# Quarter-row gather on 128 partitions, one load queue without a wait, and a reordered start and end in a gated expert kernel

## The chip, the cores and the metric

The kernel runs on 1 core of one Trainium2 chip. Its metric is the device time of one execution in microseconds. A profiled execution gives a span (first to last instruction) and a time of its own, which is a little longer than the span.

## The reference, cut to what matters

Input x is 32 batches of 32 channels by 256 columns. Each batch picks one of 200 matrices of 32 by 32, and its channels are mixed by it. The 1024 mixed rows (tokens) go through a mixture of 8 experts with top-2 choice, beside a shared expert, and the result is added to x:

```python
w = weights[conditions]                      # (32, 32, 32), conditions: 32 indices
xf = einsum('bct,bcd->bdt', x, w).reshape(1024, 256)
scores = sigmoid(xf @ gate_w.T)              # (1024, 8)
_, sel = top_k(scores + expert_bias, 2)
...                                          # each chosen expert sees xf * its score
h = silu(rin @ w1[e].T) * (rin @ w3[e].T)    # hidden width 128
out_sorted = out_sorted + m * (h @ w2[e].T)
shared = silu(xf @ sw1.T) * (xf @ sw3.T) @ sw2.T
return x + routed + shared
```

## The kernel before, in words

Tokens lie along the free dimension, in eight tiles of 128 and two groups (g) of 512; the 256 columns are two halves (m) of 128 partitions. Each engine runs its own program, written out by hand; semaphores are the only ties between them.

The start. SP's queue sends the index list, the first half of x, waits until the gather has been issued (`gather_started`, L218), and then sends the second half of x, the gate weights, the bias, the shared expert's weights, the routed experts' weights in two transfers and the residual (L215 to L225). GpSimd waits for the index list and issues one indirect DMA (L257) that fetches 32 rows of 4 KB, one matrix for each of 32 partitions. VectorE turns them in blocks of 32x32 (L386). VectorE and ScalarE copy the turned matrices into a block-diagonal tile `cond_diag`, four blocks j for each group (L326, L328, L390, L392). TensorE meanwhile runs `WARM_UP` = 30 matmuls on zeros (L530), and then mixes: 32 matmuls of 128 columns in float32 into four banks out_ps[m][g] (L538).

The middle. Every product is made of float32r parts: a high part (a cast by ScalarE) and a low part (the difference, by VectorE for activations and GpSimd for weights). ScalarE casts the gate weights (L331), then the shared expert's weights (L305, L308), then the four banks of mixed x to xt_hi (L339); VectorE makes xt_lo (L401). TensorE computes the gate logits (L548), then the shared expert's up products (L576) into a_ps and b_ps. Between them the routing runs on VectorE, and the chosen scores are written to `scratch` and read back as one row of 1024 scales per expert (L227, L233). Up and down products (L576, L599) of the experts follow in pairs; out_ps collects the sum and takes the residual (L486). How many pairs run depends on the data; here the shared expert and four routed ones.

The end. The last down step leaves its sums in the order (m=0, g=0), (1, 0), (0, 1), (1, 1) and counts each in `summed`. Before them VectorE makes the last hid_lo (L447), which TensorE needs. ScalarE copies the banks m=0 (L378), VectorE the banks m=1 (L524), and SP stores the four pieces of 256 KB in that order (L249).

Of the kernel before, what the change touches and what calls it, by code (L numbers as in the profile page):

```python
# [28 lines left out]
F32 = mybir.dt.float32  # L29
# [13 lines left out]
PER_TILE = P // CH  # L43
GROUPS = 2
# [6 lines left out]
WCOLS = W13 + DIM  # L51
PAIRS = EXPERTS // 2
KEY_BASE = float(2 ** 23)
HBUFS = 4
WARM_UP = 30


def adaln_ffn_kernel(nc, x, index, cond_w, bias, gate, weights, residual, scratch, out):
    with ExitStack() as ctx:
# [11 lines left out]
        index_sb = sb("index_sb", [BATCH, 1], I32)  # L71
        cond_rows = sb("cond_rows", [BATCH, CH, CH])
        cond_turned = sb("cond_turned", [CH, CH, BATCH])
        cond_diag = sb("cond_diag", [P, TILES, P])
        gate_in = sb("gate_in", [P, KT, EXPERTS])
# [5 lines left out]
        bias_sb = sb("bias_sb", [P, EXPERTS])  # L81
        w_in = sb("w_in", [P, EXPERTS + 1, WCOLS])
# [52 lines left out]
        gate_loaded = sem("gate_loaded")  # L135
        shared_loaded = sem("shared_loaded")
        routed_loaded = sem("routed_loaded")
        residual_loaded = sem("residual_loaded")
        gather_started = sem("gather_started")
# [29 lines left out]
        first_scale_loaded = sem("first_scale_loaded")  # L169
# [37 lines left out]
        turned = cond_turned[:].rearrange("c d (i j) -> c i d j", j=PER_TILE)  # L207

        def diag_block(g, j):

            return cond_diag[j * CH:(j + 1) * CH, g * GTILES:(g + 1) * GTILES, j * CH:(j + 1) * CH]

        @block.sync
        def _(sp):
            sp.dma_start(index_sb[:], index).then_inc(index_loaded, 16)  # L215
            sp.dma_start(x_in[:, 0:GTILES, :], x[:, 0:GTILES, :]).then_inc(x_loaded[0], 16)

            sp.wait_ge(gather_started, 1)  # L218
            sp.dma_start(x_in[:, GTILES:TILES, :], x[:, GTILES:TILES, :]).then_inc(x_loaded[1], 16)
            sp.dma_start(gate_in[:], gate).then_inc(gate_loaded, 16)  # L220
            sp.dma_start(bias_sb[:], bias.partition_broadcast(P)).then_inc(gate_loaded, 16)
            sp.dma_start(w_in[:, 0, :], weights[:, 0, :]).then_inc(shared_loaded, 16)
            for e in (1, 1 + PAIRS):
# [7 lines left out]
            def load_scale(turn, cell, loaded):  # L231
                e = expert_of(sp, turn)
                sp.dma_start(scale[:, cell, :], rows[bass.ds(e, 1), :].to_broadcast([P, TOKENS])).then_inc(loaded, 16)  # L233

            sp.wait_ge(scale_written, 16)
            load_scale(1, 0, first_scale_loaded)
            load_scale(2, 1, scale_loaded)
            running = pairs_to_run(sp)

            def load_scales(i):  # L240
                sp.wait_ge(scale_loaded, i * 32 - 16)
                for turn in (i * 2 + 1, i * 2 + 2):
                    load_scale(turn, turn - 1, scale_loaded)

            further_pairs(sp, running, load_scales)
            for g in range(GROUPS):
                for m in range(KT):
                    sp.wait_ge(result_ready[m], g + 1)
                    sp.dma_start(out[:, m, g * GT:(g + 1) * GT],  # L249
                                 result[:, m, g * GT:(g + 1) * GT]).then_inc(out_stored, 16)  # L250
            sp.wait_ge(out_stored, 16 * GROUPS * KT)

        @block.gpsimd
        def _(pool):

            pool.wait_ge(index_loaded, 16)
            pool.indirect_dma_start(  # L257
                out=cond_rows[:].rearrange("b c d -> b (c d)"), out_offset=None,
                in_=cond_w, in_offset=bass.IndirectOffsetOnAxis(ap=index_sb[:].bitcast(U32), axis=0),
                engine_sem=gather_started,  # L260
# [12 lines left out]
            def w13_low(turn, slot, source):  # L273
                for which in range(2):
                    pool.wait_ge(w13_hi_ready, turn * 2 + which + 1)
                    part = slice(which * W1, (which + 1) * W1)
                    pool.tensor_tensor(w13_lo[slot][:, part], w_in[:, source, part], w13_hi[slot][:, part].bitcast(F32),  # L277
                                       ALU.subtract).then_inc(w13_lo_ready, 1)

            def w2_low(turn, slot, source):  # L280
                pool.wait_ge(w2_hi_ready, turn + 1)
                pool.tensor_tensor(w2_lo[slot][:], w_in[:, source, W13:WCOLS], w2_hi[slot][:].bitcast(F32),  # L282
                                   ALU.subtract).then_inc(w2_lo_ready, 1)

            def pair(turn):

                first, then, next_ = (expert_of(pool, turn + k) for k in range(3))
                w13_low(turn + 1, 0, bass.ds(then + 1, 1))
                w2_low(turn, 1, bass.ds(first + 1, 1))
                w13_low(turn + 2, 1, bass.ds(next_ + 1, 1))  # L290
                w2_low(turn + 1, 0, bass.ds(then + 1, 1))

            w13_low(0, 0, 0)
            w2_low(0, 0, 0)
            w13_low(1, 1, bass.ds(expert_of(pool, 1) + 1, 1))
# [5 lines left out]
        def _(act):  # L301
            def w13_high(slot, source):
                for which in range(2):
                    part = slice(which * W1, (which + 1) * W1)
                    act.copy(w13_hi[slot][:, part], w_in[:, source, part]).then_inc(w13_hi_ready, 1)  # L305

            def w2_high(slot, source):
                act.copy(w2_hi[slot][:], w_in[:, source, W13:WCOLS]).then_inc(w2_hi_ready, 1)  # L308
# [10 lines left out]


# [5 lines left out]
            act.copy(diag_block(0, 3), turned[:, 0:GTILES, :, 3]).then_inc(diag_ready[0], 1)  # L326
            for j in (2, 3):
                act.copy(diag_block(1, j), turned[:, GTILES:TILES, :, j]).then_inc(diag_ready[1], 1)  # L328
            act.wait_ge(gate_loaded, 32)
            act.wait_ge(gate_zeroed, 1)  # L330
            act.copy(gate_split[:, :, 0:EXPERTS], gate_in[:]).then_inc(gate_hi_ready, 1)  # L331
            act.wait_ge(shared_loaded, 16)
            w13_high(0, 0)
            w2_high(0, 0)

            for g in range(GROUPS):
                for m in range(KT):
                    act.wait_ge(mixed_ready, g * KT + m + 1)
                    act.copy(xt_hi[:, m, g * GT:(g + 1) * GT], out_ps[m][g][:]).then_inc(xt_hi_ready, 1)  # L339
# [12 lines left out]
            w13_high(1, bass.ds(expert_of(act, 1) + 1, 1))  # L352
# [3 lines left out]
            def pair(turn):  # L356
# [5 lines left out]
                w13_high(0, bass.ds(then + 1, 1))  # L362
                high_step(n, 2)
                w2_high(1, bass.ds(first + 1, 1))
# [3 lines left out]
                w13_high(1, bass.ds(next_ + 1, 1))  # L368
                high_step(n + 2, 4)
                w2_high(0, bass.ds(then + 1, 1))  # L370
# [5 lines left out]
            for g in range(GROUPS):  # L376
                act.wait_ge(summed, running * 8 + (2 * g + 1))
                act.copy(result[:, 0, g * GT:(g + 1) * GT], out_ps[0][g][:]).then_inc(result_ready[0], 1)  # L378

        @block.vector  # L380
        def _(dve):
            dve.memset(warm[:], 0.0).then_inc(warm_zeroed, 1)  # L382
            dve.memset(cond_diag[:], 0.0).then_inc(diag_zeroed, 1)
# [5 lines left out]
            for j in (0, 1, 2):  # L389
                dve.tensor_copy(diag_block(0, j), turned[:, 0:GTILES, :, j]).then_inc(diag_ready[0], 1)  # L390
            for j in (0, 1):
                dve.tensor_copy(diag_block(1, j), turned[:, GTILES:TILES, :, j]).then_inc(diag_ready[1], 1)  # L392
            dve.wait_ge(gate_hi_ready, 1)
            dve.tensor_tensor(gate_split[:, :, EXPERTS:2 * EXPERTS], gate_in[:],
                              gate_split[:, :, 0:EXPERTS].bitcast(F32), ALU.subtract).then_inc(gate_lo_ready, 1)
            dve.wait_ge(constants_ready, 5)
            dve.tensor_scalar(falling[:], falling_i[:], KEY_BASE, None, ALU.add).then_inc(ordering, 1)
            for g in range(GROUPS):
                for m in range(KT):
                    dve.wait_ge(xt_hi_ready, g * KT + m + 1)  # L400
                    dve.tensor_tensor(xt_lo[:, m, g * GT:(g + 1) * GT], out_ps[m][g][:],  # L401
                                      xt_hi[:, m, g * GT:(g + 1) * GT].bitcast(F32),
                                      ALU.subtract).then_inc(xt_lo_ready, 1)
# [4 lines left out]
            def then(instruction, done=None):  # L408
# [13 lines left out]
                                   bias_sb[:].rearrange("p (o e) -> p o e", o=1).to_broadcast(grid), ALU.add))  # L422
# [88 lines left out]
            def pair(i):  # L511
                for n in range(i * 4 + 2, i * 4 + 6):
                    if n == 2:
                        dve.wait_ge(first_scale_loaded, 16)
# [7 lines left out]
            for g in range(GROUPS):  # L522
                dve.wait_ge(summed, running * 8 + (2 * g + 2))
                dve.tensor_copy(result[:, 1, g * GT:(g + 1) * GT], out_ps[1][g][:]).then_inc(result_ready[1], 1)  # L524
# [172 lines left out]
```

## Time and profile before

| | us |
|---|---|
| median of 3 runs (65.0 to 65.25) | 65.17 |
| the profiled execution, its own time | 64.68 |
| its span | 62.9 |
| TensorE busy | 57.1 |
| VectorE busy | 40.4 |
| ScalarE busy | 26.6 |
| GpSimd busy | 15.8 |

The mean granted TensorE clock is 0.997 of full speed. Busy times are sums over a span whose stages have different limits; the busy time of TensorE contains the matmuls on zeros. The span begins with about 10 us of loading and preparing and ends with about 3 us of storing. PE is TensorE's matmul side, PEld its weight load, DVE VectorE, ACT ScalarE, POOL GpSimd, and SPq the queue of SP.

### The profile page before, as it was taken

How to read it: one execution, taken by the hardware profiler on the slowest of the kernel's cores; microseconds unless marked ns; L12 is line 12 of the kernel's file. 1: busy time of each engine (PE TensorE's matmuls, PEld its weight loads, DVE VectorE, ACT ScalarE, POOL GpSimd, SP SyncE). 2: the span in 40 equal slices, each digit the busy share in tenths (PEclk: the TensorE clock that was granted, in tenths of full speed). 3: DMA queues.
4: the chain of work that ended last, by engine and by line, in shares of the span. 5: the costliest groups of instructions: out<-in, count | busy, mean ns of one | idle time of the engine just before them, and what ended most of it. 6: DMA issues, size and time to landing. Idle time of an engine off the chain costs nothing.

```text
span 62.9 us, 905 instructions
## 1 busy us (share of the span) xinstructions
PE 57.1 (91%) x261; PEld 42.3 (67%) x261; DVE 40.4 (64%) x83; ACT 26.6 (42%) x53; POOL 15.8 (25%) x29
## 2 busy tenths in 40 slices
PE   2999995999999999999999999999999999999600
PEld 0334435997688575888887788887888888887200
DVE  3500498285059795945999999869397584886500
ACT  5400019966357248000881647137641265407300
POOL 1370000930000005300393066400940038400000
PEclk9999999999999999999999999999999999999998
DMA  0478799999980000388209740000000000000592
GB/s 0 115 258 289 138 412 414 430 414 446 396 360 16 0 8 13 94 245 211 117 16 274 195 193 0 0 0 0 10 5 0 0 0 10 0 0 0 224 361 82
DMA packets 2486, 9.03 MB, mean 144 GB/s; under 512 B 592, under 2 KB 656, under 8 KB 2096
## 3 DMA queue, kind: packets, MB, share of 16 engines
q1 hardware_dynamic: 2432, 8.83, 39.2%
q0 software_dynamic: 48, 0.13, 0.9%
q8 instruction: 3, 0.05, 0.3%
q14 instruction: 3, 0.02, 0.1%
HBM read 7.88 MB, written 1.08 MB: 142 GB/s over the span
## 4 chain that ended last, share of the span: by engine, by line
PE 78%; DMA 10%; DVE 5%; issue 1%
PE a_ps L576 23%; PE out_ps L599 22%; PE b_ps L576 22%; DMA cond_rows<-cond_w,index_sb 7%; PE out_ps L538 6%; DVE cond_turned L386 3%; DMA index_sb<-index 3%; PE a_ps L548 1%; PE b_ps L548 1%; DVE cond_diag L390 1%; DVE result L524 1%; PE out_ps L610 1%; PE out_ps L620 0%; PE out_ps L625 0%
## 5 line engine op out<-in xcount | busy, mean ns | idle before, releaser
L277 POOL TENSOR_TENSOR w_lo<-w_in,w_hi 128x256 fp32r<-128x256 f32 x12 | 9.7, 829 | 34.8 <-ACT w_hi L305 34.8
L318 ACT CAST hid_hi<-hidden 128x512 fp32r<-128x512 f32 x10 | 6.2, 621 | 10.3 <-DVE hidden L503 8.8
L530 PE MATMUL a_ps<-warm 128*128 128x512 bf16 x30 | 8.2, 442 | 1.2 <-DVE warm L382 1.2
L447 DVE TENSOR_TENSOR hid_lo<-hidden,hid_hi 128x512 fp32r<-128x512 f32 x10 | 7.9, 793 | 2.1 <-ACT hid_hi L318 2.1
L313 ACT ACTIVATE silu<-sa 128x512 f32<-128x512 f32 x8 | 5.1, 633 | 9.7 <-DVE sa L496 9.7
L496 DVE TENSOR_TENSOR sa<-a_ps,scale 128x512 f32<-128x512 f32 x8 | 5.5, 686 | 4.8 <-PE a_ps L576 3.2
L576 PE MATMUL a_ps<-xt_hi,w_hi 128*128 128x512 f32 x20 | 8.0, 398 | 0.1
L576 PE MATMUL b_ps<-xt_hi,w_hi 128*128 128x512 f32 x20 | 7.9, 397 | 0.0
L599 PE MATMUL out_ps<-hid_hi,w_hi 128*128 128x512 f32 x20 | 7.9, 396 | 0.0
L599 PE MATMUL out_ps<-hid_hi,w_lo 128*128 128x512 f32 x20 | 7.9, 396 | 0.0
L576 PE MATMUL b_ps<-xt_lo,w_hi 128*128 128x512 f32 x20 | 7.9, 395 | 0.0
L576 PE MATMUL a_ps<-xt_lo,w_hi 128*128 128x512 f32 x20 | 7.8, 392 | 0.0
L530 PEld LDWEIGHTS a_ps<-warm 128*128 128x128 bf16 x30 | 3.3, 112 | 5.7 <-issue 2.1
L503 DVE TENSOR_TENSOR hidden<-silu,sb 128x512 f32<-128x512 f32 x8 | 6.3, 782 | 0.8
L599 PE MATMUL out_ps<-hid_lo,w_hi 128*128 128x512 f32 x20 | 6.7, 400 | 0.0
L576 PE MATMUL a_ps<-xt_hi,w_lo 128*128 128x512 f32 x20 | 6.5, 398 | 0.0
L576 PE MATMUL b_ps<-xt_hi,w_lo 128*128 128x512 f32 x20 | 6.2, 391 | 0.0
L500 DVE TENSOR_TENSOR sb<-b_ps,scale 128x512 f32<-128x512 f32 x8 | 5.5, 683 | 0.1
L386 DVE STREAM_TRANSPOSE cond_turned<-cond_rows 32x1024 f32<-32x1024 f32 x1 | 1.9, 1947 | 4.7 <-DMA cond_rows<-cond_w,index_sb 4.7
L576 PEld LDWEIGHTS a_ps<-xt_hi,w_hi 128*128 128x128 f32 x20 | 3.8, 188 | 1.4 <-issue 0.5
L305 ACT CAST w_hi<-w_in 128x256 fp32r (+1 forms) x12 | 4.2, 398 | 1.0 <-DVE order L470 1.0
L282 POOL TENSOR_TENSOR w_lo<-w_in,w_hi 128x256 fp32r<-128x256 f32 x5 | 4.2, 847 | 1.3 <-ACT w_hi L308 1.1
(80 smaller groups left out, 74.6 us busy)
## 6 DMA issues: line engine op xcount, KB each, us to landing
w_in<-weights SPq DMA_DIRECT2D x2, 1536.0 KB, 8.7
scale<-scratch SPq DMA_DIRECT2D x4, 512.0 KB, 4.7
x_in<-x SPq DMA_DIRECT2D x2, 512.0 KB, 4.0
residual_sb<-residual SPq DMA_DIRECT2D x1, 1024.0 KB, 12.2
out<-result SPq DMA_DIRECT2D x4, 256.0 KB, 2.5
w_in<-weights SPq DMA_DIRECT2D x1, 384.0 KB, 4.1
scratch<-chosen_t SPq DMA_DIRECT2D x1, 32.0 KB, 1.8
index_sb<-index SPq DMA_DIRECT2D x1, 0.1 KB, 1.6
```

The costliest lines, as they stand in the source:

```text
L277: pool.tensor_tensor(w13_lo[slot][:, part], w_in[:, source, part], w13_hi[slot][:, part].bitcast(F32), ALU.subtract).then_inc(w13_lo_ready, 1)
L282: pool.tensor_tensor(w2_lo[slot][:], w_in[:, source, W13:WCOLS], w2_hi[slot][:].bitcast(F32), ALU.subtract).then_inc(w2_lo_ready, 1)
L305: act.copy(w13_hi[slot][:, part], w_in[:, source, part]).then_inc(w13_hi_ready, 1)
L313: act.activation(silu[k % 2][:], sa[k % 2][:], ACT.Silu).then_inc(silu_ready, 1)
L318: act.copy(hid_hi[k % HBUFS][:], hidden[k % 2][:]).then_inc(hid_hi_ready, 1)
L447: dve.tensor_tensor(hid_lo[k % HBUFS][:], hidden[k % 2][:], hid_hi[k % HBUFS][:].bitcast(F32), ALU.subtract).then_inc(hid_lo_ready, 1)
L496: dve.tensor_tensor(sa[k % 2][:], a_ps[k % 2][:], span, ALU.mult).then_inc(sa_ready, 1)
L500: dve.tensor_tensor(sbb[k % 2][:], b_ps[k % 2][:], span, ALU.mult).then_inc(sb_ready, 1)
L503: dve.tensor_tensor(hidden[k % 2][:], silu[k % 2][:], sbb[k % 2][:], ALU.mult).then_inc(hidden_ready, 1)
L530: pe.matmul(a_ps[0][:], warm[:, 0:P], warm[:], start=True, stop=True)
L576: last = pe.matmul(bank[:], wv[slot][:, col:col + HID], xv[:, m, g * GT:(g + 1) * GT], start=(i == 0), stop=(i == len(passes) - 1))
L599: last = pe.matmul(out_ps[m][g][:], wv[slot][:, m * P:(m + 1) * P], hv[k % HBUFS][:], start=first and i in (0, 2), stop=final and hv is hi ...
```

## The change

- The gather fetches 128 rows of 1 KB, four for each batch: the host lays the matrices out as 4 x 200 rows of 8 by 32, gives the index list four times over (128 values), and GpSimd adds 200 times the quarter number. That number comes from an iota on GpSimd and two operations on VectorE.
- The transpose is 128x256 in place of 32x1024. Of the copies into the diagonal tile VectorE makes blocks 0 and 1 and ScalarE blocks 2 and 3, in both groups.
- The shared expert's weights, the gate weights and the bias are one tile `first_in`, loaded by one DMA. SP no longer waits for the gather: index, both halves of x, the first weights, the routed weights and the residual are sent one behind the other.
- 13 warm-up matmuls in place of 30.
- ScalarE takes xt_hi of the mixed banks ahead of weight casts, VectorE takes xt_lo(0, 0) ahead of the gate's low part.
- The leading expert's scales are loaded in two DMAs, one for each group.
- At the end VectorE copies the banks m=0 and ScalarE the banks m=1; ScalarE copies the last one in two halves. SP stores four pieces, ScalarE's own queue the last half.

```diff
-WARM_UP = 30
+WARM_UP = 13
...
+        index_sb = sb("index_sb", [P, 1], I32)
+        quarter = sb("quarter", [P, 1], I32)
+        row_sb = sb("row_sb", [P, 1], I32)
+        cond_rows = sb("cond_rows", [P, QROWS * CH])
+        cond_turned = sb("cond_turned", [P, QROWS * CH])
...
             sp.dma_start(x_in[:, 0:GTILES, :], x[:, 0:GTILES, :]).then_inc(x_loaded[0], 16)
-
-            sp.wait_ge(gather_started, 1)
             sp.dma_start(x_in[:, GTILES:TILES, :], x[:, GTILES:TILES, :]).then_inc(x_loaded[1], 16)
-            sp.dma_start(gate_in[:], gate).then_inc(gate_loaded, 16)
-            sp.dma_start(bias_sb[:], bias.partition_broadcast(P)).then_inc(gate_loaded, 16)
-            sp.dma_start(w_in[:, 0, :], weights[:, 0, :]).then_inc(shared_loaded, 16)
-            for e in (1, 1 + PAIRS):
+            sp.dma_start(first_in[:], first).then_inc(first_loaded, 16)
+            for e in (0, PAIRS):
...
+            leading, runner_up = expert_of(sp, 1), expert_of(sp, 2)
             sp.wait_ge(scale_written, 16)
-            load_scale(1, 0, first_scale_loaded)
-            load_scale(2, 1, scale_loaded)
+            for g, part in enumerate((FIRST_GROUP, SECOND_GROUP)):
+                load_scale(leading, 0, part, first_scale_loaded[g])
+            load_scale(runner_up, 1, slice(0, TOKENS), scale_loaded)
...
+            for m, i, part in ((0, 1, FIRST_GROUP), (1, 1, FIRST_GROUP), (0, 2, SECOND_GROUP), (1, 2, LAST[0])):
+                sp.wait_ge(result_ready[m], i)
+                sp.dma_start(out[:, m, part], result[:, m, part]).then_inc(out_stored, 16)
...
+            pool.iota(quarter[:], pattern=[[0, 1]], base=0, channel_multiplier=1).then_inc(quarter_ready, 1)
             pool.wait_ge(index_loaded, 16)
+            pool.wait_ge(quarter_ready, 3)
+            pool.tensor_tensor(row_sb[:], index_sb[:], quarter[:], ALU.add).then_inc(row_ready, 1)
+            pool.wait_ge(row_ready, 1)
             pool.indirect_dma_start(
+                out=cond_rows[:], out_offset=None,
+                in_=cond_w, in_offset=bass.IndirectOffsetOnAxis(ap=row_sb[:].bitcast(U32), axis=0),
...
+            mixed_high(0, 0)
+            act.wait_ge(first_loaded, 16)
             act.wait_ge(gate_zeroed, 1)
+            act.copy(gate_split[:, :, 0:EXPERTS], gate_in).then_inc(gate_hi_ready, 1)
+            mixed_high(0, 1)
+            w13_high_half(0, first_in, 0)
+            mixed_high(1, 0)
+            mixed_high(1, 1)
+            w13_high_half(0, first_in, 1)
+            w2_high(0, first_in)
...
+            act.wait_ge(summed, running * 8 + 2)
+            act.copy(result[:, 1, FIRST_GROUP], out_ps[1][0][:]).then_inc(result_ready[1], 1)
+            act.wait_ge(summed, running * 8 + 4)
+            for part in LAST:
+                act.copy(result[:, 1, part], out_ps[1][1][:, part.start - GT:part.stop - GT]).then_inc(result_ready[1], 1)
+            act.wait_ge(result_ready[1], 3)
+            act.dma_start(out[:, 1, LAST[1]], result[:, 1, LAST[1]]).then_inc(out_stored, 16)
...
+            dve.tensor_scalar(quarter[:], quarter[:], QUARTERS - 1, None, ALU.bitwise_and).then_inc(quarter_ready, 1)
+            dve.wait_ge(quarter_ready, 2)
+            dve.tensor_scalar(quarter[:], quarter[:], float(STATES), None, ALU.mult).then_inc(quarter_ready, 1)
...
-            dve.transpose(cond_turned[:], cond_rows[:].rearrange("b c d -> b d c")).then_inc(cond_turned_ready, 1)
+            dve.transpose(cond_turned[:], cond_rows[:]).then_inc(cond_turned_ready, 1)
...
+            for g, part in enumerate((FIRST_GROUP, SECOND_GROUP)):
+                dve.wait_ge(summed, running * 8 + (2 * g + 1))
+                dve.tensor_copy(result[:, 0, part], out_ps[0][g][:]).then_inc(result_ready[0], 1)
```

## Rows read from the trace of the kernel before

**Rows 1.** Page, part 1: busy us, share of the span, instructions.
```profile
PE 57.1 (91%) x261; PEld 42.3 (67%) x261; DVE 40.4 (64%) x83; ACT 26.6 (42%) x53; POOL 15.8 (25%) x29
```

**Rows 2.** Chain that ended last, in order: start us, us, what.
```profile
0.75 1.59 DMA index_sb<-index
...
2.62 4.52 DMA cond_rows<-cond_w,index_sb
...
10.13 3.81 PE out_ps L538 x32
...
54.95 4.23 PE out_ps L599 x18
...
59.20 0.69 DVE result L524
```

**Rows 3.** Timeline of SP's queue, 0 to 11: start us, us, what.
```profile
0.75 0.41 SPq L215 DMA_DIRECT2D index_sb<-index  x1
...
3.64 0.33 SPq L219 DMA_DIRECT2D x_in<-x  x1
```

**Rows 4.** Timeline of GpSimd and VectorE, 0 to 11.
```profile
2.62 0.99 POOL L257 DMA_INDIRECT cond_rows<-cond_w,index_sb  x1 [2.17 <-DMA index_sb<-index]
...
3.84 0.12 POOL L264 MEMSET eights<- 128x1 f32 x1
...
1.30 0.91 DVE L383 MEMSET cond_diag<- 128x1024 f32 x1 [0.16 <-issue]
2.22 0.27 DVE L384 MEMSET gate_split<- 128x256 f32 x1
7.17 1.95 DVE L386 STREAM_TRANSPOSE cond_turned<-cond_rows 32x1024 f32<-32x1024 f32 x1 [4.68 <-DMA cond_rows<-cond_w,index_sb]
```

**Rows 5.** The same timeline: VectorE's and ScalarE's copies into the diagonal tile.
```profile
9.15 0.83 DVE L390 COPY cond_diag<-cond_turned 32x128 f32<-32x128 f32 x3
...
9.64 0.83 ACT L328 COPY cond_diag<-cond_turned 32x128 f32<-32x128 f32 x2
```

**Rows 6.** Windows of the head: us, busy by engine, then PEclk, DMA share, GB/s.
```profile
4.20:4.70 0.50, 0.50 (x3) 0.21 (x2) 0.00 (x0) 0.00 (x0) 0.25 (x2) 1.00 0.60 131
...
8.20:9.20 1.00, 1.00 (x6) 0.37 (x4) 0.97 (x2) 0.00 (x0) 0.00 (x0) 1.00 1.14 445
```

**Rows 7.** Windows again: warm-up, the long stretch, and the idle end.
```profile
1.20:4.60 3.40, 3.40 (x9) 1.28 (x10) 1.18 (x2) 1.03 (x2) 1.78 (x8) 1.00 0.51 164
4.70:9.50 4.80, 4.72 (x22) 1.96 (x20) 2.27 (x3) 0.29 (x1) 0.00 (x0) 1.00 0.88 275
...
14.00:59.20 45.20, 45.06 (x199) 35.21 (x197) 33.13 (x70) 20.95 (x41) 11.75 (x14) 1.00 0.27 95
...
59.20:62.40 3.20, 0.00 (x0) 0.00 (x0) 0.69 (x1) 0.11 (x1) 0.00 (x0) 1.00 0.79 281
62.50:62.90 0.40, 0.00 (x0) 0.00 (x0) 0.00 (x0) 0.00 (x0) 0.00 (x0) 0.50 0.00 0
```

**Rows 8.** Timeline of the middle: the first gate pass, GpSimd's subtraction, the first scales.
```profile
13.70 0.48 PE L548 MATMUL a_ps<-xt_hi,gate_split 128*128 128x512 f32 x1
...
11.09 1.41 POOL L277 TENSOR_TENSOR w_lo<-w_in,w_hi 128x256 fp32r<-128x256 f32 x2 [6.64 <-ACT w_hi L305]
...
29.66 0.68 DVE L500 TENSOR_TENSOR sb<-b_ps,scale 128x512 f32<-128x512 f32 x1
...
30.97 0.19 PEld L576 LDWEIGHTS a_ps<-xt_hi,w_hi 128*128 128x128 f32 x1
```

**Rows 9.** Timeline and windows of the end: VectorE, SP, the stores.
```profile
57.16 0.69 DVE L447 TENSOR_TENSOR hid_lo<-hidden,hid_hi 128x512 fp32r<-128x512 f32 x1 [0.69 <-ACT hid_hi L318]
...
57.94 2.30 SPq L249 DMA_DIRECT2D out<-result  x4
...
58.70:59.20 0.50, 0.46 (x2) 0.02 (x1) 0.00 (x1) 0.47 (x1) 0.00 (x0) 1.00 0.79 299
59.20:61.70 2.50, 0.00 (x0) 0.00 (x0) 0.69 (x1) 0.11 (x1) 0.00 (x0) 1.00 1.00 357
```

More of the change, by code:

```diff
@@ L43 @@
 PER_TILE = P // CH
+QUARTERS = 4
+STATES = 200
+QROWS = CH // QUARTERS
 GROUPS = 2
@@ L51 @@
 WCOLS = W13 + DIM
+GATE_AT = WCOLS
+BIAS_AT = GATE_AT + KT * 8
+FIRST = BIAS_AT + 8
 PAIRS = EXPERTS // 2
@@ L54, with adaln_ffn_kernel @@
 HBUFS = 4
-WARM_UP = 30
-def adaln_ffn_kernel(nc, x, index, cond_w, bias, gate, weights, residual, scratch, out):
+WARM_UP = 13
+FIRST_GROUP, SECOND_GROUP = slice(0, GT), slice(GT, TOKENS)
+LAST = (slice(GT, GT + GT // 2), slice(GT + GT // 2, TOKENS))
+def adaln_ffn_kernel(nc, x, index, cond_w, first, weights, residual, scratch, out):
     with ExitStack() as ctx:
@@ L168, in adaln_ffn_kernel @@
         scale_loaded = sem("scale_loaded")
-        first_scale_loaded = sem("first_scale_loaded")
+        first_scale_loaded = [sem(f"first_scale_loaded{g}") for g in range(GROUPS)]
         ab_ready = sem("ab_ready")
@@ L287, in pair @@
                 first, then, next_ = (expert_of(pool, turn + k) for k in range(3))
[L288 to L295, printed above, removed]
+                w13_low(turn + 1, 0, routed_in(then))
+                w2_low(turn, 1, routed_in(first))
+                w13_low(turn + 2, 1, routed_in(next_))
+                w2_low(turn + 1, 0, routed_in(then))
+            w13_low(0, 0, first_in)
+            w2_low(0, 0, first_in)
+            w13_low(1, 1, routed_in(expert_of(pool, 1)))
             running = pairs_to_run(pool)
@@ L301, in _, with w13_high_half @@
         def _(act):
+            def w13_high_half(slot, source, which):
+                part = slice(which * W1, (which + 1) * W1)
+                act.copy(w13_hi[slot][:, part], source[:, part]).then_inc(w13_hi_ready, 1)
             def w13_high(slot, source):
                 for which in range(2):
-                    part = slice(which * W1, (which + 1) * W1)
-                    act.copy(w13_hi[slot][:, part], w_in[:, source, part]).then_inc(w13_hi_ready, 1)
+                    w13_high_half(slot, source, which)
             def w2_high(slot, source):
-                act.copy(w2_hi[slot][:], w_in[:, source, W13:WCOLS]).then_inc(w2_hi_ready, 1)
+                act.copy(w2_hi[slot][:], source[:, W13:WCOLS]).then_inc(w2_hi_ready, 1)
             def silu_step(n, k):
@@ L325, in _, with mixed_high @@
             act.wait_ge(cond_turned_ready, 1)
[L326 to L329, printed above, removed]
-            act.wait_ge(gate_zeroed, 1)
[L331 to L339, printed above, removed]
+            for g in range(GROUPS):
+                for j in (2, 3):
+                    act.copy(diag_block(g, j), turned_block(g, j)).then_inc(diag_ready[g], 1)
+            def mixed_high(g, m):
+                act.wait_ge(mixed_ready, g * KT + m + 1)
+                act.copy(xt_hi[:, m, g * GT:(g + 1) * GT], out_ps[m][g][:]).then_inc(xt_hi_ready, 1)
+            mixed_high(0, 0)
+            act.wait_ge(first_loaded, 16)
+            act.wait_ge(gate_zeroed, 1)
+            act.copy(gate_split[:, :, 0:EXPERTS], gate_in).then_inc(gate_hi_ready, 1)
[5 more added lines that the diff above has]
+            w2_high(0, first_in)
             for g in range(GROUPS):
@@ L361, in pair @@
                 silu_step(n, 2)
-                w13_high(0, bass.ds(then + 1, 1))
+                w13_high(0, routed_in(then))
                 high_step(n, 2)
-                w2_high(1, bass.ds(first + 1, 1))
+                w2_high(1, routed_in(first))
                 silu_step(n + 1, 3)
@@ L678 @@
     gate = np.asarray(L0_ffn_gate_w).T.reshape(KT, P, EXPERTS).transpose(1, 0, 2)
+    bias = np.tile(np.asarray(L0_ffn_expert_bias).reshape(1, EXPERTS), (P, 1))
+    first = np.concatenate([weights[:, 0], gate.reshape(P, KT * EXPERTS), bias], axis=1)
+    index = np.asarray(itok_B_1_198).reshape(TILES, PER_TILE).T
+    index = np.repeat(index.reshape(BATCH, 1), QUARTERS, axis=0)
+    cond_w = np.asarray(L0_cond_weights).transpose(0, 2, 1).reshape(STATES, QROWS, QUARTERS, CH).transpose(2, 0, 1, 3)
     arrays = {
         "x": x_tiles,
-        "index": np.asarray(itok_B_1_198).reshape(BATCH, 1),
-        "cond_w": np.asarray(L0_cond_weights).reshape(-1, CH * CH),
-        "bias": np.asarray(L0_ffn_expert_bias),
-        "gate": gate,
-        "weights": weights,
+        "index": index,
+        "cond_w": cond_w.reshape(-1, QROWS * CH),
+        "first": first,
+        "weights": weights[:, 1:],
         "residual": residual,
```

94 lines of the change are left out of this document (43 added, 51 removed).

## The prediction

> **What bounds the kernel now.** I read the page's busy shares first: TensorE is busy 57.1 of 62.9 us [rows 1]. That includes 8.22 us of warm-up matmuls, so a share says little; the chain of waits says which part is work. In the chain [rows 2] the reader is to see two halves. Up to 10.13 us it holds no matmul: the index list lands at 2.34, the gather runs from 2.62 to 7.14, VectorE transposes for 1.95 [rows 4], then copies diagonal blocks. From 10.13 on it is TensorE alone, to 59.17, and one windows row says how tightly: 45.06 busy of 45.20 us from 14.00 to 59.20 [rows 7]. The last copy ends at 59.89 and the span at 62.9: 3 us are the stores. So time can come from three places: the head before 10.13, the stores, or less work on TensorE. The diff leaves the matmuls after the warm-up as they are. I therefore cost the head and the tail and look between them only for new waits.
>
> The profiled execution took 64.68 us, 1.8 more than its span, and the runs' median is 65.17. I sum differences against the profiled execution and add the sum to the median.
>
> **Index and row number.** The index list becomes 128 rows of 4 bytes in place of 32. Its issue to landing is now 1.59 us [rows 2]. An issue of 128 rows holds SP no longer than one of 32 (0.41 for the list, 0.33 for half of x, [rows 3]); the landing can be later. Bounds: 0, and +0.6 if the time above an issue (1.2 us) grows by half. I take +0.20, nearer the first, by SP's equal issues. Then GpSimd adds the quarter's offset. No such add is in the trace: GpSimd's smallest 128x1 operation is the 0.12 us memset, and its first 128x256 subtraction is 0.7 [rows 4, 8]. Between 0.1 and 0.7 I take 0.15, by the 128x1 row, and 0.05 for the wait on its own semaphore: +0.20. The iota and VectorE's two operations on it run before 2.3 us, in front of the zeroing of the diagonal tile (0.91 from 1.30, [rows 4]); each costs about 0.12, by the same memset. That zeroing has over 4 us to spare before the transpose ends, so they cost nothing; only without that cover would they cost their 0.36.
>
> **The gather.** Its issue takes 0.99 for 32 rows. Bounds for 128: 0 more, and 3 us more if it is all per row. SP's equal issues speak for the low end: +0.10. From the end of the issue (3.61) to the landing are 3.53 us [rows 2, 4]. The index list, a small transfer on free queues, is through in 1.59 with its issue, and 128 KB at 357 GB/s [rows 9] are another 0.37. So about 1.6 us of the 3.53 are waiting, beside x's second half (issued at 3.64) and for whichever engine is last. No row splits them. But soon after the issue, in 4.20 to 4.70, the engines are busy for 0.60 only [rows 6], with the gather open for two more microseconds: it is late on some engines, not short of bandwidth. The change gives each of 16 engines eight rows of 1 KB over 128 partitions in place of two of 4 KB into 32, which evens the work. It also removes SP's wait for the gather, so x, the first weights and all other weights stand in the queue beside it. Bounds of the 3.53: down to 2.0 (1.59 + 0.37) if nothing waits; up to about 6.5 if all of x and the first weights pass first and weight rows come in between. I take 2.9, somewhat nearer the low end since that row is the stronger sign: -0.60. Index, add, issue and transfer together: 0.20 + 0.20 + 0.10 - 0.60 = **-0.10**; the gather lands near 7.04.
>
> **Transpose and diagonal blocks.** The transpose becomes 128x256 in place of 32x1024. Its time is 1947 ns for 1024 elements per partition [rows 4]. Bounds: 0.49 if the time goes with the elements of a partition, 1.95 if with all elements. The zeroing of 128x1024 in 0.91 and of 128x256 in 0.27 [rows 4] shows an engine that pays by elements per partition, so 0.52: **-1.43**. VectorE's three copies (0.83, [rows 5]) become two, and ScalarE's one for the first group becomes two. ScalarE starts 0.06 later and takes 0.83 for two [rows 5], so the four blocks are there 0.05 later, now by ScalarE: **+0.05**. The strides differ, the 128 elements are the same.
>
> **Mixing to the last matmul.** Mixing would start at 10.13 - 0.10 - 1.43 + 0.05 = 8.65. The warm-up has 13 matmuls: eight at 0.43 us (the nine started in 1.20 to 4.60) and five at 0.21 (22 in 4.80 us, [rows 7]) end at about 5.7, so it is out of the way; at 30 it would run to 9.42 and cost 0.8 of what was won. (The granted clock reads 1.00 in both stretches; 512 columns in 0.43 and in 0.21 us are its levels of 1.2 and 2.4 GHz.) TensorE then stands idle for 2.9 us where it now stands for 0.7. After its last matmul (59.16) the granted clock still reads 1.00 from 59.20 to 62.40 and 0.50 from 62.50 on [rows 7], so 3.2 us of idleness were survived once: I cost this at 0. The Trainium skill, TensorE: Matmul & The Clock Gate, section Why this matters for your kernels, advises against idle gaps of TensorE between bursts, as they bring the half-rate clock back. By that rule the sum would take in the 1.70 of the first rival below and come to 66.0; by the row of the end it stays. The first weights and the x ahead of them are 1.45 MB, 4.0 us at about 360 GB/s from 2.4 on (right behind the index list), and are there by 7.0, well before ScalarE wants them (8.65 + 0.95 for a bank, + 0.6 for an eviction). Putting evictions first and weight casts after wins nothing: now TensorE's first gate pass begins at 13.70 [rows 8], before the last mixing matmul has drained (13.94, [rows 2]). What the reordering delays is the second weight half and w2, cast 0.8 us later against mixing and then subtracted by GpSimd for 0.7 each. The low part of the second half would be there 5.8 us after mixing starts, needed only after 7.8. ScalarE's logit copies queue behind those casts: about 5.4 against 4.8 us after mixing starts for the first, while the second still waits for its matmul at 5.95, the one the routing needs. So 0. The leading expert's scales in two DMAs: now VectorE finishes the product that TensorE asks for at L638 (29.66 + 0.68) at 30.34, while TensorE gets there at 30.97 [rows 8]. Halves land no later, SP issues one DMA more (0.34), nobody on the path waits: 0. Without that cover 0.34 would count.
>
> **The tail.** Today ScalarE, idle by then, evicts out_ps0, SP issues its store at 57.94, and all four stores run as one stream: 357 GB/s and a DMA share of 1.00 through 59.20 to 61.70, and 299 already in 58.70 to 59.20 [rows 9]. One megabyte from 58.8 is over at 61.9: the stream's start sets its end. The diff swaps the engines. VectorE now has out_ps0, but until 57.85 it is busy with hid_lo, which TensorE needs first. Its copy runs 57.88 to 58.57, and SP's list has this store first, so the stream begins at 58.60 in place of 57.94; ScalarE's piece, ready at 58.38, waits behind it. **+0.65**. Bounds: +0.80 if rows of 1 KB in the last pieces are slow, and -0.35 if the last piece decides, which is half as big and issued by ScalarE at about 60.0 where SP's last went out at 59.9. The share of 1.00 over 2.5 us speaks for the first.
>
> Sum: -0.10 - 1.43 + 0.05 + 0.65 = **-0.83**. 65.17 - 0.83 = **64.3 us**.
>
> **The rivals.**
>
> *The clock falls in the new gap* (ends slower). For it: 13 warm-up matmuls in place of 30, and an idle stretch four times as long, right in front of work that is all on the path. Against it: the idle end of the trace above. In the warm-up TensorE worked 3.4 us at the low level before it sped up [rows 7]; repeated here, 3.4 us would be spent on what takes 1.70 at the high one: +1.70, thus 66.0. It decides once the clock is down by the time mixing starts. The advice of TensorE: Matmul & The Clock Gate in the Trainium skill, weighed above, is this rival.
>
> *The gather sinks behind the weights.* With no wait in SP's queue its 12 KB weight rows start near 6.4 us, each 0.44 us on one of 16 engines at 445 GB/s [rows 6]. If half of an engine's eight gathered rows each meet one: +1.8, thus 66.1. For it: the gather took 3.53 us beside far less traffic. Against: it should be nearly through by then, and while the engines carry x they have room.
>
> *The stream of stores is not what ends.* Then -0.35 for the tail in place of +0.65: -1.83, thus 63.3. A gather that lands at its lower bound (-0.9 more) gives nearly the same time.
>
> *The head gains, and nothing comes out.* Issue and landing of the finer gather eat 0.8 more than I took: 65.1.
>
> **How the numbers follow.** Forecast 0.47 (its own range 63.6 to 65.0), fast tail or gather 0.13, clock 0.17, sunk gather 0.15, no change 0.08. What a measurement here can tell from no change is 0.5%, 0.33 us: below 64.84 is faster, above 65.50 slower. Faster: 0.37 + 0.13 + 0.02 + 0.02 + 0.01 = 0.55. Same: 0.09 + 0 + 0.03 + 0.04 + 0.06 = 0.22. Slower: 0.01 + 0 + 0.12 + 0.09 + 0.01 = 0.23. The range is 63.1 to 66.3: it holds the forecast, the fast case and the single failures, and leaves out two at once.
>
> **What would show it.** In the chain: gather landing at 6.4 to 7.7; transpose near 0.52; mixing starting near 8.65; TensorE unbroken after it and 49.0 us from the start of mixing to its end; SP's first store 1.3 us after the first final sum instead of 0.6. A mixing stage longer than 3.81 us means the clock. A gather after 8 means the queue. The forecast is wrong if TensorE's work after mixing is stretched, or if the stores' stream starts late without the end moving.

## The result and the profile after

The changed kernel takes 69.66 us (median of 4 runs, 69.32 to 70.27) against 65.21 before (65.00 to 65.36): 1.070 times as long, 95% interval 1.065 to 1.075. The forecast was 64.3 with a range of 63.1 to 66.3. The profiled execution took 69.57 us, its span is 67.7. The ratios with an interval, here and below, leave out executions more than 1.5% above the fastest of their kernel; where such executions bear on the argument, the text gives their times.

The chain that ended last of the changed kernel (start us, us, what), beside [rows 2]:

```profile
0.75 2.07 DMA index_sb<-index
...
2.90 0.20 POOL row_sb L276
...
3.38 7.33 DMA cond_rows<-cond_w,row_sb
...
10.73 0.46 DVE cond_turned L420
...
12.02 6.02 PE out_ps L576 x32
...
59.03 4.23 PE out_ps L637 x18
63.26 0.02 issue
63.28 0.65 ACT result L406 x2
```

The reader is to see four differences, which give the whole of the 4.8 us between the two spans; the medians lie 4.5 apart (TensorE's work from the end of mixing, 18.04, to 63.26 takes 45.2 us as before):

| | before | after | difference |
|---|---|---|---|
| start to gather landed | 7.14 | 10.71 | +3.57 |
| transpose and diagonal copies | 2.99 | 1.31 | -1.68 |
| mixing | 3.81 | 6.02 | +2.21 |
| last matmul's end to the end of the span | 3.7 | 4.4 | +0.7 |
| sum, and the spans' difference | | | +4.8 |

The slices of the page show where the clock was low, and windows of the same trace give the place (us, busy by engine, then PEclk, DMA share, GB/s):

```profile
PE   2999000899999999999999999999999999999300
...
PEclk9999995555999999999999999999999999999999
```

```profile
6.80:9.80 3.00, 0.00 (x0) 0.00 (x0) 0.00 (x0) 0.00 (x0) 0.00 (x0) 1.00 1.00 379
9.90:12.00 2.10, 0.00 (x0) 0.01 (x1) 1.15 (x5) 0.68 (x3) 0.00 (x0) 0.50 0.99 404
12.00:16.60 4.60, 4.58 (x21) 4.60 (x22) 1.27 (x5) 2.07 (x6) 0.00 (x0) 0.50 1.00 424
16.70:18.00 1.30, 1.30 (x13) 1.30 (x13) 0.61 (x2) 0.59 (x1) 0.72 (x1) 1.00 0.61 258
```

TensorE ends its warm-up at 6.74 and is idle to 12.02. From 9.90 the granted clock reads 0.50 and stays there until mixing has run for 4.6 us: 21 matmuls fall into those 4.60 and 13 into the 1.30 after them (one that crosses a bound is counted in both windows). The stores begin later against the last matmul: SP's first goes out at 62.57, 0.7 before the end of TensorE's work, where before it was 1.2 ([rows 9], 57.94 against 59.18).

```profile
62.57 1.83 SPq L267 DMA_DIRECT2D out<-result  x4
```

### The profile page after: what moved, and what is told of

The parts are those of the page before. It is cut to its first block, busy times and chain, and to the rows that moved or that the text cites. A ratio compares the mean times of both kernels' runs of the same rounds, so it can differ in the third digit from the quotient of the medians.

```text
span 67.7 us, 878 instructions
## 1 busy us (share of the span) xinstructions
PE 56.7 (84%) x244; PEld 43.2 (64%) x244; DVE 38.9 (57%) x84; ACT 26.6 (39%) x55; POOL 16.7 (25%) x31
## 4 chain that ended last, share of the span: by engine, by line
PE 76%; DMA 14%; ACT 2%; issue 1%; DVE 1%; POOL 0%; ACTq 0%
PE a_ps L614 21%; PE out_ps L637 21%; PE b_ps L614 21%; DMA cond_rows<-cond_w,row_sb 11%; PE out_ps L576 9%; DMA index_sb<-index 3%; PE a_ps L586 1%; PE b_ps L586 1%; ACT result L406 1%; PE out_ps L648 1%; ACT cond_diag L349 1%; DVE cond_turned L420 1%; PE out_ps L658 0%; POOL row_sb L276 0%; PE out_ps L663 0%
## 5 line engine op out<-in xcount | busy, mean ns | idle before, releaser
L297 POOL TENSOR_TENSOR w_lo<-w_in,w_hi 128x256 fp32r<-128x256 f32 x10 | 8.6, 885 | 24.3 <-ACT w_hi L324 24.3
L576 PE MATMUL out_ps<-cond_diag,x_in 128*128 128x128 f32 x32 | 6.0, 375 | 5.3 <-ACT cond_diag L349 5.3
L576 PEld LDWEIGHTS out_ps<-cond_diag,x_in 128*128 128x128 f32 x32 | 5.9, 287 | 6.0 <-issue 6.0
L568 PE MATMUL a_ps<-warm 128*128 128x512 bf16 x13 | 5.5, 618 | 1.2 <-DVE warm L412 1.2
L431 DVE TENSOR_TENSOR xt_lo<-out_ps,xt_hi 128x512 fp32r<-128x512 f32 x4 | 2.8, 692 | 4.2 <-ACT xt_hi L353 4.2
L349 ACT COPY cond_diag<-cond_turned 32x128 f32<-32x128 f32 x4 | 1.2, 292 | 9.1 <-DVE cond_turned L420 9.0
```

The source lines that it names most:

```text
L297: pool.tensor_tensor(w13_lo[slot][:, part], source[:, part], w13_hi[slot][:, part].bitcast(F32), ALU.subtract).then_inc(w13_lo_ready, 1)
L568: pe.matmul(a_ps[0][:], warm[:, 0:P], warm[:], start=True, stop=True)
L576: last = pe.matmul(out_ps[m][g][:, i * P:(i + 1) * P], x_in[:, t, m * P:(m + 1) * P], cond_diag[:, t, :], start=True, stop=True)
```

## Theories

Q: the gather is late because of SP's transfers, which now stand ahead of it and beside it. Rival R: 128 small rows are slow in themselves. C: the low clock comes from TensorE's idle gap. Rival: mixing is slow through the new layout or the transfers beside it. T: the end of the store stream is set by its start. Rival: by its last piece.

## The experiments

**One wait put back.**

```diff
             sp.dma_start(x_in[:, 0:GTILES, :], x[:, 0:GTILES, :]).then_inc(x_loaded[0], 16)
+            sp.wait_ge(gather_started, 1)
             sp.dma_start(x_in[:, GTILES:TILES, :], x[:, GTILES:TILES, :]).then_inc(x_loaded[1], 16)
...
+                engine_sem=gather_started,
```

> The changed kernel with one wait put back: SP sends the index list and the first half of x, then waits until the gather is issued, then the rest. If the gather is late because of what SP has queued ahead of it, it lands near 7.9 (it took 3.53 us after its issue in the kernel before, here from 4.5 at the latest), mixing starts near 9.2, TensorE's idle gap shrinks from 5.3 to 2.5 us, and the time falls by 2.8 us or, if the clock then holds, by 5.0: 66.9 or 64.7. If the finer gather itself is slow (128 rows of 1 KB), it still lands 6.2 us after its issue and the time stays at 69.6.

Measured: 63.23 us (62.94 to 63.27), 0.969 of the kernel before, interval 0.965 to 0.973. Its chain:

```profile
0.75 2.04 DMA index_sb<-index
...
3.35 3.31 DMA cond_rows<-cond_w,row_sb
...
6.68 0.46 DVE cond_turned L423
...
7.97 3.81 PE out_ps L579 x32
```

The gather needs 3.31 from issue to landing in place of 7.33, and mixing starts 1.2 earlier than the expectation had it. It is also 1.2 less than the old gather took beside nearly the same transfers (4.52, [rows 2]; 4.92 and 5.04 in two other traces of that start). R falls: the fine gather is the faster one. One line in SP's list was worth 6.4 us: 4.05 of them are the gather's landing (6.66 against 10.71), 2.2 the clock, which now holds.

**The same question in the old kernel**: only its wait (L218) removed.

> The kernel before without SP's wait for the gather, the gather itself unchanged (32 rows of 4 KB). If SP's queue delays it, it lands about 2.7 us later than 7.14, near 9.8, and the time rises by 2.7 us to 67.9; the clock holds, as 30 warm-up matmuls end at 9.4 and the gap is about 3.3. If the gather's shape is the cause, it lands as before and the time stays at 65.2.

Measured: 66.75 us (median of 5; three of them 66.55 to 66.75), 1.023 times before, interval 1.018 to 1.027. The other two took 67.62 and 70.60. The trace is that of 67.62; its chain shows:

```profile
2.64 7.37 DMA cond_rows<-cond_w,index_sb
...
12.94 3.81 PE out_ps L537 x32
```

Q holds for 32 rows of 4 KB too: 7.37 us in place of 4.52 in this trace. The typical loss, 1.7 us, is smaller than in this execution, and less than the 2.7 expected; how late the gather was in the typical ones no trace shows. In this execution the clock holds with 30 warm-up matmuls although TensorE was idle for 3.6 us, as its windows show; in the one of 70.60 us the mean granted clock was 0.95, so it did not hold there.

```profile
9.30:12.90 3.60, 0.03 (x1) 0.00 (x0) 2.74 (x5) 0.83 (x3) 0.00 (x0) 1.00 1.02 434
12.90:16.80 3.90, 3.87 (x33) 3.87 (x34) 2.34 (x7) 3.17 (x9) 2.10 (x3) 1.00 0.98 417
```

**What is ahead, what is beside.** The wait behind the first weights:

```diff
             sp.dma_start(first_in[:], first).then_inc(first_loaded, 16)
+            sp.wait_ge(gather_started, 1)
             for e in (0, PAIRS):
```

> The changed kernel with SP's wait for the gather's issue put behind the first weights: x and the first weights stand ahead of the gather (as changed), only the routed weights and the residual come after it. If the gather waits for what was queued ahead of it, its rows still start only when the first weights are through (near 7.7), and it lands near 9.5, about 1 us earlier than in the changed kernel because no long weight rows come in between; the clock still falls and the time is 68.6. If the routed weights beside it are what delays it, it lands near 7 and the time is about 63.5 to 64.

```profile
3.36 4.91 DMA cond_rows<-cond_w,row_sb
```

The gather lands at 8.26. That is 1.6 us later than with only half of x ahead, with x's second half and the first weights ahead of it, and 2.4 earlier than in the changed kernel, where SP does not hold back the routed weights and the residual either. Neither expectation had it; both parts count. (Time 64.66 in the one of four executions that kept the clock, 66.4 to 67.7 in the others.)

Then the order of the queues itself, with the routed weights sent ahead and x's second half, the first weights and the residual behind the wait:

```diff
+            for e in (0, PAIRS):
+                sp.dma_start(w_in[:, e:e + PAIRS, :], weights[:, e:e + PAIRS, :]).then_inc(routed_loaded, 16)
+            sp.wait_ge(gather_started, 1)
             sp.dma_start(x_in[:, GTILES:TILES, :], x[:, GTILES:TILES, :]).then_inc(x_loaded[1], 16)
```

> The changed kernel with the routed weights (3 MB in rows of 12 KB) sent right behind the first half of x, ahead of the gather; the second half of x, the first weights and the residual wait for its issue. If a queue ahead is served in strict order, the gather's rows start when the weights are through, near 11.5, and it lands after 12. If the engines take turns, its rows start within about 1.5 us of the end of its issue (4.5) and it lands near 8.

```profile
3.35 7.27 DMA cond_rows<-cond_w,row_sb
```

It lands at 10.62 (one execution, 69.75 us), between both. The packets in the trace say how: the first of the gather's 32 packets starts at 7.8 us, 3.4 after the end of its issue, when about 1.8 MB of SP's transfers had started, and the last ends at 9.8. In the kernel with one wait put back the first starts 0.7 after the end of the issue. The later of the two weight transfers landed only after 13 us (11.7 after its issue), so part of the queue was passed; but a gather that took its turn at once would have landed far earlier. The Trainium skill, DMA: Bandwidth & Descriptors, section Queues, rings and completion order, says that an engine takes turns between the queues it has work for. By that alone the gather would have been out by about 8 (the estimate in the expectation). The traces decide: the gather waits first for much of what is queued, and then shares. Why it waits is not settled.

And nothing but the index list ahead (SP's wait in front of the first half of x):

> The changed kernel with SP's wait for the gather's issue directly behind the index list, so that even the first half of x comes after it. If the first half of x delays the gather, it lands before 6.2 in place of 6.65; if not, near 6.65. Either way x is issued at 4.5 in place of 1.2 and lands near 8.3, so mixing starts near 8.4 in place of 8.0 and the time is 63.6 against 63.2.

Measured: 65.71 us (65.54 to 66.76, 4 executions), the kernel before 65.18 beside it. Chain:

```profile
3.35 1.13 DMA cond_rows<-cond_w,row_sb
...
4.49 4.21 DMA x_in<-x
...
8.75 5.54 PE out_ps L579 x32
```

The copies into the diagonal tile start at 7.22, exactly as with the first half of x ahead, so that half costs the gather nothing. Mixing now waits for x until 8.75 (+0.8), and it takes 5.54 in place of 3.81 (+1.7); together they are the 2.5 us above 63.2. I had left the second out. Its windows show that the clock fell when mixing was already running, behind an idle gap of 1.9 us:

```profile
6.90:8.70 1.80, 0.00 (x0) 0.00 (x0) 1.24 (x6) 1.17 (x4) 0.00 (x0) 1.00 0.85 287
8.80:10.00 1.20, 1.20 (x11) 1.20 (x12) 0.00 (x0) 0.06 (x1) 0.00 (x0) 1.00 1.02 372
10.10:13.40 3.30, 3.30 (x17) 3.24 (x16) 1.47 (x3) 1.59 (x5) 0.25 (x1) 0.50 1.03 402
```

**The clock.** `WARM_UP = 13` set to 30 in the changed kernel:

> The changed kernel with 30 warm-up matmuls in place of 13. If the low clock comes from TensorE's idle gap of 5.3 us, the gap becomes 2.6 us or less, mixing takes 3.8 instead of 6.0, and the time falls by 2.2 us to 67.4, with the gather as late as before. If mixing is slow for another reason (the new order in the diagonal tile, transfers beside it), it stays at 6.0 and the time at 69.6.

```profile
3.35 7.09 DMA cond_rows<-cond_w,row_sb
...
11.76 3.81 PE out_ps L576 x32
```

Measured: 67.23 us, 2.4 below the changed kernel; three of the four executions took 66.96 to 67.29, the fourth 69.77 with a mean granted clock of 0.97. The gather is as late as before, mixing is back at 3.81. The rival of C falls: same layout, same transfers. The run makes the warm-up longer and the gap behind it shorter (1.8 us) at once, so it does not separate the two; that the gap matters with 13 matmuls too is shown by the wait put back, where it shrinks from 5.3 to 1.1 us and the clock holds in all four executions.

The other way round, 30 set to 13 in the kernel before:

> The kernel before with 13 warm-up matmuls, nothing else changed. Its gap becomes 10.1 - 5.7 = 4.4 us. If such a gap lowers the clock, mixing takes 5.5 to 6.3 instead of 3.8 and the time rises by 1.7 to 2.5, to 67. If the low clock in the changed kernel needed more than the gap, the time stays at 65.1, as mixing does not start later or earlier.

Measured: 67.62 us (66.57 to 68.19), 1.032 times before, interval 1.023 to 1.041. Windows of its trace:

```profile
5.70:9.00 3.30, 0.63 (x3) 0.10 (x1) 1.43 (x1) 0.00 (x0) 0.00 (x0) 1.00 0.86 252
9.10:10.40 1.30, 0.00 (x0) 0.00 (x0) 1.17 (x5) 0.80 (x2) 0.00 (x0) 0.50 1.08 442
10.50:15.80 5.30, 5.30 (x25) 5.30 (x26) 2.00 (x6) 2.62 (x7) 2.10 (x3) 0.50 1.00 424
```

One number alone costs the old kernel 2.5 us (67.62 against 65.14 beside it), with the gather in time; all four executions have a mean granted clock below 0.98. The profiled one, at 68.2 the longest, has an idle gap of 4.15 us. The Trainium skill, TensorE: Matmul & The Clock Gate, section Why this matters for your kernels, advises against such gaps; these rows agree, those of the 30 warm-up matmuls with 3.6 us of idleness do not.

**The end.** The old evictions and stores in the changed kernel:

```diff
-            act.wait_ge(summed, running * 8 + 2)
-            act.copy(result[:, 1, FIRST_GROUP], out_ps[1][0][:]).then_inc(result_ready[1], 1)
...
+            for g in range(GROUPS):
+                act.wait_ge(summed, running * 8 + (2 * g + 1))
+                act.copy(result[:, 0, g * GT:(g + 1) * GT], out_ps[0][g][:]).then_inc(result_ready[0], 1)
```

> The changed kernel with the evictions and stores of the kernel before at its end. If the start of the store stream sets its end, SP's first store goes out 0.6 after the first final sum instead of 1.3 and the time falls by 0.7 us to 68.9. If the last store decides, the time rises by 0.3 to 69.9, since the last piece is whole again.

```profile
62.12 2.31 SPq L268 DMA_DIRECT2D out<-result  x4
```

and the windows of its end:

```profile
63.00:65.50 2.50, 0.34 (x2) 0.00 (x0) 0.69 (x1) 0.49 (x1) 0.00 (x0) 1.00 1.02 373
```

TensorE ends at 63.36 here, so SP's first store goes out 1.2 before that and the span ends 3.6 after it, against 0.7 and 4.4. The time is 68.46 (68.11 to 69.08), 1.2 less than 69.66, of which the tail accounts for 0.8; the spread of these runs is as large as the rest.

And the new end in the kernel before:

> The kernel before with only the changed end (VectorE copies m=0, ScalarE m=1 with the last bank in halves, ScalarE stores the last half). If the stream's start sets its end the time rises by 0.7 us to 65.8; if the last piece decides it falls by 0.3 to 64.8.

Measured: 65.97 us (65.67 to 66.22) beside 65.04: 1.015, interval 1.011 to 1.019. The new end alone costs 0.9 us. The rival, that the last piece decides, has the wrong sign both ways. But the new end differs in more than its start: it also splits the last store and issues one half from ScalarE's queue, and these runs do not separate the two. T itself is tested further below, where the start alone moves.

**The order of evictions and casts**, in the kernel with the wait:

```diff
-            mixed_high(0, 0)
             act.wait_ge(first_loaded, 16)
             act.wait_ge(gate_zeroed, 1)
             act.copy(gate_split[:, :, 0:EXPERTS], gate_in).then_inc(gate_hi_ready, 1)
...
+            w13_high(0, first_in)
             w2_high(0, first_in)
+            for g in range(GROUPS):
+                for m in range(KT):
+                    mixed_high(g, m)
```

> The changed kernel with SP's wait back and ScalarE's old order: gate weights and all casts of the first weights ahead of the evictions of mixed x. My prediction costed the new order at 0. With the earlier start the first weights land at 10.3, after the first bank is mixed (9.1), so the old order would hold the evictions until 11.3 and the logits by about 1 us: 64.2, where the clock holds. If the order is worth nothing here too: 63.2.

Measured: 64.85 us (median of 10, nine of them 64.7 to 65.0, the tenth 67.14 with a mean granted clock of 0.948), 1.6 above 63.23 and 0.65 above the expectation. ScalarE's timeline and TensorE's waits:

```profile
10.20 0.20 ACT L360 CAST gate_split<-first_in 128x16 fp32r<-128x16 f32 x1 [1.69 <-DMA first_in<-first]
...
11.23 2.03 ACT L356 CAST xt_hi<-out_ps 128x512 fp32r<-128x512 f32 x4
```

```profile
PE a_ps L587 <- DVE gate_split L438: 1.2, 1, 1.2
```

The evictions start at 11.23 in place of 9.14, and TensorE waits 1.2 us in front of the gate passes. What it waits for last is the gate's low part, which VectorE makes behind xt_lo(0, 0) here as in the changed kernel; its 0.41 us in the chain belongs to ScalarE's old order beside VectorE's new one, and the old order of both was not run.

**A version that beats both.** Wait and old end, with 13 warm-up matmuls:

> The changed kernel with the wait behind the first half of x and the old end. If the stream of stores starts 0.66 us earlier and that sets the end, 63.2 becomes 62.5. If the last piece decides, it becomes 63.5.

> As the run before it, but ScalarE copies the first bank in two halves and SP stores each, so the stream starts with 128 KB about 0.25 us earlier. If the start of the stream sets its end: 62.3, 0.25 below the old end. If the stream is bound elsewhere, or the extra store costs: 62.5 or 62.6.

The first took 62.59 and 62.94 us in two executions and 64.04 and 64.15 in the others; the second (ScalarE's first copy in halves, five stores) 62.37 and 62.69, 64.02 and 64.05. The longer ones have a mean granted clock of 0.972 or 0.973. The trace of such a one, of the second kernel, shows its timeline of TensorE and two windows:

```profile
1.20 4.53 PE L575 MATMUL a_ps<-warm 128*128 128x512 bf16 x13 [1.20 <-DVE warm L419]
8.01 1.41 PE L583 MATMUL out_ps<-cond_diag,x_in 128*128 128x128 f32 x5 [2.28 <-ACT cond_diag L357]
```

```profile
5.80:7.80 2.00, 0.00 (x0) 0.00 (x0) 0.99 (x4) 0.52 (x2) 0.00 (x0) 1.00 0.90 249
7.90:11.10 3.20, 3.09 (x14) 3.12 (x15) 0.77 (x4) 1.37 (x4) 0.00 (x0) 0.50 0.99 374
```

An idle gap of 2.3 us was enough here, and 13 matmuls are too few even with the gather in time: in the four executions first shown with the wait (63.23) the clock held, in half of these eight it did not. The gap itself varies: 13 warm-up matmuls took 4.5 us here and 5.7 in the trace with one wait put back, as they sped up earlier or later. So both again with 18:

```diff
-WARM_UP = 13
+WARM_UP = 18
```

> The changed kernel with SP's wait back, the old end, and 18 warm-up matmuls. If the granted clock falls in some executions because 13 warm-ups leave TensorE idle for up to 3 us, 18 leave at most 1.5 and every execution keeps the clock: all near 62.7, none near 64. If the spread over executions has another cause, some stay near 64.1 as with 13. If 18 run into mixing's start (7.9) the times rise by 0.2 to 0.4 at most.

> The same with ScalarE's first copy in two halves. If an earlier start of the store stream is worth its 0.25 us: 62.45. If not: 62.7 or more.

Measured: 62.61 us (62.37 to 62.80, 6 runs; ratio 0.963, interval 0.959 to 0.967) and 62.45 us (62.33 to 62.60, 6 runs; 0.962, interval 0.958 to 0.965). All twelve keep the clock (0.986 to 1.00). Timeline of TensorE, then SP's stores, of the second:

```profile
1.20 6.08 PE L575 MATMUL a_ps<-warm 128*128 128x512 bf16 x18 [1.20 <-DVE warm L419]
8.02 1.24 PE L583 MATMUL out_ps<-cond_diag,x_in 128*128 128x128 f32 x9 [0.74 <-ACT cond_diag L357]
...
55.59 0.83 SPq L270 DMA_DIRECT2D out<-result  x2
56.48 1.64 SPq L274 DMA_DIRECT2D out<-result  x3
```

Both beat the kernel before by 2.5 us or more and the changed kernel by 7. The halved first copy is not shown to be worth its expected 0.25 us: the medians differ by 0.16 and the intervals overlap. The two traces speak against it. SP's first store goes out 1.23 us before TensorE's end without the halves (56.14 against 57.37) and 1.45 before it with them (55.59 against 57.04), yet after TensorE's end the spans go on for 3.6 and 3.9 us (61.0 and 60.9 in all), and the executions by their own times for 5.43 and 5.41. Windows of the last microsecond of TensorE's work and the 2.5 us after it, first without, then with the halves:

```profile
56.37:57.37 1.00, 0.99 (x5) 0.46 (x3) 0.32 (x1) 0.44 (x1) 0.00 (x0) 1.00 0.38 143
57.37:59.87 2.50, 0.00 (x0) 0.00 (x0) 0.69 (x1) 0.14 (x1) 0.00 (x0) 0.92 0.99 361
```

```profile
56.04:57.04 1.00, 0.98 (x5) 0.45 (x3) 0.32 (x1) 0.45 (x1) 0.00 (x0) 1.00 0.47 158
57.04:59.54 2.50, 0.00 (x0) 0.00 (x0) 0.69 (x1) 0.14 (x1) 0.00 (x0) 1.00 0.97 356
```

Both streams are over 2.5 us after TensorE's end. So T is not shown as it stands: the one run that moves the start alone, though with one store more, does not move the end.

## Why the prediction was wrong, step by step

- **The gather's transfer, forecast 2.9 us, measured 6.2** (3.38 + 1.12 to 10.71). This is the first failed step. The sign of the shape was right: with the wait in place the same term is 2.2 (3.35 + 1.13 to 6.66), 1.3 below the old 3.53, more than the 0.6 that I took. My reason for it, eight small rows for each engine in place of two large ones, is not what the pages show: 128 rows of 1 KB travel in as many packets as 32 of 4 KB (last section). Why the fine gather is faster stays open. But I took the removed wait as worth little, because the engines were busy for only 0.60 just then. That row was read under the wait: it shows what the wait kept free, not what would be free without it. The rival "sunk behind the weights" had the mechanism, with 1.8 us more where 3.3 came (6.2 against 2.9), since I let it begin only where weight rows stand, while x and the first weights already cost 1.6. Its sign, a gather that lands after 8 us, is what came.
- **The clock, costed at 0, measured +2.2.** This is the second failed step. The row of the end, 3.2 us idle at full clock, followed on 45 us of dense work; behind a short warm-up 1.9 us were enough in another run. What I cut, the warm-up, was part of what held the clock. The first rival carried it at 1.70 and a chance of 0.17; the low level lasted 4.6 us of mixing and not 3.4. I also held it independent of the gather. The gap, forecast at 2.9, was 5.3: the gather's lateness widened it, though the warm-up ended at 6.74 and not at the 5.7 of my sum (its 13 matmuls took 5.54 us). Both failures came together, and the range had left out "two at once". The late gather was not needed for it: with the gather in time the clock fell in half of the eight executions with the wait and the old end, and in the old kernel with 13 warm-up matmuls.
- **Index and row number, forecast +0.40, measured +0.76** (3.38 against 2.62): the list lands 0.48 later instead of 0.20, and add and waits take 0.28 more instead of 0.20. The issue costs +0.13, forecast 0.10.
- **Transpose, forecast -1.43, measured -1.50**: 0.44 us for 256 elements per partition, 1.95 for 1024. **Diagonal copies, forecast +0.05, measured -0.16**: ScalarE's copy takes 0.30 from the new layout in place of 0.40.
- **From mixing to the last matmul**, no new wait: right, 45.2 us as before. The order of evictions costed at 0 is right for the kernel as changed, where the first weights had long been there; with the early gather ScalarE's new order is worth 1.6. It was a step in support of a start that this kernel never reached.
- **The tail, forecast +0.65, measured +0.7**, and 0.9 by itself in the kernel before: right in size. Its mechanism, the start of the stream, is not shown: an earlier start in two pieces gained nothing after TensorE's end, and what the extra store from ScalarE's queue costs was not run by itself. That the size came out may be luck in part.

Sum of the terms as measured: 3.57 - 1.68 + 2.21 + 0.7 = 4.8, in place of -0.83. With the wait in place and the clock held, the forecast's own terms come to -1.9 (63.23 against 65.09), better than forecast. Three parts of the change undid the rest: the wait removed, the short warm-up and the new end. What the single load of the first weights and the split load of the scales are worth, no run shows.

## What to carry to other kernels

Do not issue a small transfer on the path behind large ones, even from another queue (4.05 us here): hold the large ones back until it has been issued. Before a wait is removed, ask what the queue looks like without it; rows measured under the wait do not say. Costs with one cause belong in one scenario: whatever makes TensorE's first work late also widens the idle gap that lowers its clock, and the warm-up must be long enough for the latest start. Where the stores are the end, give the first piece to the engine that is idle at that moment and try the end by itself: here the old end was 0.8 us better than the new one, and a finer first piece gained nothing clear.

## What the runs showed of the hardware beyond that

- The 128 rows of 1 KB travel in as many packets as the 32 rows of 4 KB did, 32 of 4 KB and 16 of 4 bytes in both traces. The page of the kernel before, then of the changed one (queue: packets, MB, share):

```profile
q0 software_dynamic: 48, 0.13, 0.9%
```

```profile
q0 software_dynamic: 48, 0.13, 0.7%
```

- The indirect DMA took nearly the same 7.1 to 7.4 us from issue to landing in five kernels, with 32 rows or 128: in four of them SP never waits for it, in the fifth the routed weights are sent ahead. With the routed weights held back it took 4.9, and with nothing ahead but half of x 3.3.
- The transpose of 128x256 takes 0.44 us and that of 32x1024 1.95.
- The length of the idle gap alone does not tell whether the clock falls. In the traces it fell behind gaps of 4.0 to 5.3, 2.3 and 1.9 us, all after 13 warm-up matmuls, in the last case with mixing already running; it held behind 3.6 and 1.8 us after 30, and in other executions behind 1.1 to 1.8 us after 13. Without a trace, one execution each of two kernels with 30 and a late gather had a low clock too (0.95 and 0.97). Whether the work ahead of the gap decides, or where in time the gap falls, these runs do not settle.
